# Statistics stage of a graph network: the sum of four terms on TensorE in place of three VectorE passes

**Trace summary.** One profiled execution on the slowest core, in us unless ns is written; L12 is line 12 of the kernel. 1 busy time (PEld: TensorE's weight loads), 2 busy tenths in 40 slices (PEclk: granted clock), 3 DMA queues, 4 the chain that ended last, 5 costly groups with the idle time before them and its releaser, 6 DMA issues. The chain is left out here.

```text
span 5463.9 us, 53653 instructions
## 1 busy us (share of the span) xinstructions
PE 2925.5 (54%) x12670; PEld 2005.6 (37%) x12670; DVE 3471.0 (64%) x7637; ACT 2665.3 (49%) x7036; POOL 3682.8 (67%) x3545
## 2 busy tenths in 40 slices
PE   1887779997999612234888555527665122220000
PEld 1555445564666412223655344415443011110000
DVE  5989878886777535453333355567777677774555
ACT  2888644443666424444555455565444455551000
POOL 1777577774777247775777677767775676636776
PEclk9888889997989755655555555555555555555555
DMA  1444312221332384432333355563443344432222
GB/s 57 137 140 141 101 51 67 70 65 58 98 97 93 131 279 102 101 93 82 102 105 104 90 128 127 131 212 106 122 123 111 118 139 143 137 121 73 75 75 71
DMA packets 589051, 597.81 MB, mean 109 GB/s; under 512 B 397982, under 2 KB 478269, under 8 KB 581584
## 3 DMA queue, kind: packets, MB, share of 16 engines
q1 hardware_dynamic: 475616, 490.61, 28.4%
q0 software_dynamic: 113136, 103.92, 8.3%
HBM read 270.84 MB, written 323.46 MB: 109 GB/s over the span
## 5 line engine op out<-in xcount | busy, mean ns | idle before, releaser
L844 PE MATMUL pa<-hj,hp 128*128 128x392 f32 x1568 | 564.1, 514 | 38.7 <-DVE hj L1083 38.5
L1618 POOL DMA_INDIRECT gx<-rows,meta x392 | 468.5, 1195 | 131.6 <-issue 118.9
L2470 POOL DMA_INDIRECT gx<-rows,meta x392 | 414.2, 1057 | 200.5 <-issue 110.7
L831 POOL DMA_INDIRECT gv<-tab_m,meta x392 | 433.3, 1105 | 161.5 <-issue 119.2
L1339 POOL DMA_INDIRECT xo<-x_rows,meta x392 | 400.4, 1021 | 194.6 <-issue 119.2
L530 POOL DMA_INDIRECT xg<-in_x_dram,meta x392 | 397.9, 1015 | 139.0 <-issue 109.8
L831 POOL DMA_INDIRECT gv<-tab_s,meta x392 | 408.7, 1043 | 119.7 <-issue 119.7
L2688 POOL DMA_INDIRECT gx<-rows,idx x392 | 389.7, 994 | 136.4 <-issue 121.5
L2215 POOL DMA_INDIRECT gx<-rows,meta x392 | 381.2, 972 | 139.4 <-issue 119.2
L1988 POOL DMA_INDIRECT gx<-rows,meta x392 | 380.8, 972 | 131.8 <-issue 119.2
L2481 PE MATMUL bnp<-hq,meta 128*1 128x128 f32 x784 | 173.1, 412 | 498.8 <-ACT hq L2529 498.8
(11 more groups left out here) (544 smaller groups left out, 8851.1 us busy)
## 6 DMA issues: line engine op xcount, KB each, us to landing
sums<-acc SPq DMA_DIRECT2D x49, 1024.0 KB, 4.0
rows<-o SPq DMA_DIRECT2D x168, 224.0 KB, 2.2
srow<-srcT_d SPq DMA_DIRECT2D x56, 448.0 KB, 4.4
erow<-encT_d SPq DMA_DIRECT2D x56, 448.0 KB, 5.3
rows<-o SPq DMA_DIRECT2D x56, 448.0 KB, 3.4
lx<-rows SPq DMA_DIRECT2D x112, 224.0 KB, 2.9
gx<-rows,meta POOLq DMA_INDIRECT x1568, 3.3
sums<-acc SPq DMA_DIRECT2D x112, 224.0 KB, 2.3
```

The lines of the kernel that those rows point to most:

```text
L831: pool.indirect_dma_start(out=gv[:, j:j + 1], out_offset=None, in_=tab_m if first else tab_s, in_offset=bass.IndirectOffsetOnAxis(ap=meta[ ...
L844: last = nc.tensor.matmul(pa[:, 0:T], hp[:, g % 2, t, :], hj[:, g % 2, t, :], start=False, stop=False)
L1618: pool.indirect_dma_start(out=gx[:, g % NB, t, :], out_offset=None, in_=T3s, in_offset=bass.IndirectOffsetOnAxis(ap=meta[:, j, SROW:SROW + ...
L2470: pool.indirect_dma_start(out=gx[:, c % NB, t, :], out_offset=None, in_=T4, in_offset=bass.IndirectOffsetOnAxis(ap=meta[:, c * GW + t, SRO ...
```

**Timings so far.**

- time, median of 3: 5453.12 us (5452.25 to 5454.95)
- the profiled execution: its own time: 5465.67 us
- its span: 5463.9 us
- mean granted TensorE clock: 0.65 of full speed
- VectorE busy: 3471.0 us (64% of the span)
- ScalarE busy: 2665.3 us (49%)
- GpSimd busy: 3682.8 us (67%)
- TensorE busy, matmuls: 2925.5 us (54%)
- the stage's gathers (first to last issue): 4254.6 to 4854.4 us
- the stage's VectorE running sums, first to last: 4276.8 to 4917.1 us

**Reference program.**

```python
z = h[src] + h[dst] + ef
mean = segment_sum(z, dst) / deg_safe
mean_sq = segment_sum(z * z, dst) / deg_safe
std = sqrt(relu(mean_sq - mean * mean) + EPS_STD)
mx = where(has_edge, segment_max(z, dst), 0.0)
mn = where(has_edge, segment_min(z, dst), 0.0)
agg = concatenate([mean, mx, mn, std], axis=1)
amp = agg * (log_deg / AVG_D)[:, None]
att = agg * (AVG_D / where(deg > 0, log_deg, 1.0))[:, None]
h_agg = concatenate([agg, amp, att], axis=1)
h_agg = where(has_edge, h_agg, 0.0)
hc = concatenate([h, h_agg], axis=1).reshape(N, 13, d).mean(axis=1)
out = (hc - hc.mean(axis=0)) / sqrt(hc.var(axis=0) + EPS_BN) * gamma + beta
```

**Change tried.** Before, `combined` made u = largest - (negated least), then u + 3 times the row, then u + mean in three VectorE passes over 128x512, the last two behind the pass that gives the variance. Now only the variance is left there. TensorE multiplies the rows by three times the identity, mean and largest by the identity and the negated least by minus the identity, all four accumulated into one PSUM bank (two banks in turn), as soon as the group's sums are there. `finished` reads that bank where it read u, and has to wait for it (`s_four`). On TensorE the four matmuls of a group stand ahead of the 8 batch matmuls of the group before.

```diff
@@ -2397,7 +2397,7 @@
             s_el = [own(f"pna_ef{k}") for k in range(NL)]
             s_so, s_ro = [own(f"pna_so{k}") for k in range(2)], [own(f"pna_ro{k}") for k in range(2)]
             s_tabs, s_z, s_msg, s_sum, s_m2, s_var, s_sd, s_res, s_hq, s_bn = (own(f"pna_{k}") for k in ("tabs", "z", "msg", "sum", "m2", "var", "sd", "res", "hq", "bn"))
-            s_mean = own("pna_mean")
+            s_mean, s_four, s_used = own("pna_mean"), own("pna_four_terms"), own("pna_terms_used")
             s_bc, s_bt, s_bs = own("pna_carry"), own("pna_carried"), own("pna_sums_in")
             s_rim = sem("pna_rim")
             W = 4 * D
@@ -2410,6 +2410,9 @@
                 m2 = sb("m2", [P, GW, D], F32, c1)
                 v = sb("v", [P, GW, D], F32, c1)
                 u = sb("u", [P, GW, D], F32, c1)
+                minus = sb("minus", [P, P], F32, c1)
+                three = sb("three", [P, P], F32, c1)
+                ups = ps("ups", [P, 2, 512], c1)
                 hq = sb("hq", [P, 2, GW, 2 * D], F32, c1)
                 a13 = sb("a13", [P, T], F32, c1)
                 ms = sb("ms", [P, GW, D], F32, c1)
@@ -2475,7 +2478,23 @@
                     def _(pe):
                         pe.wait_ge(s_tabs, 1)
                         nc.tensor.matmul(bnp[0:1, 0:2 * D], zc[:, :], ident[:, :], start=True, stop=False)
-                        for g in range(NW):
+
+                        def four_terms(g, a, xv, n):
+                            if g >= 2:
+                                pe.wait_ge(s_used, g - 1)
+                            o = ups[:, g % 2, 0:n * D]
+                            nc.tensor.matmul(o, three[:, :], xv, start=True, stop=False)
+                            for w, k in ((ident, 0), (ident, 2), (minus, 3)):
+                                last = nc.tensor.matmul(o, w[:, :], a[:, :, k * D:(k + 1) * D], start=False, stop=k == 3)
+                            last.then_inc(s_four, 1)
+
+                        for i in range(NW + 1):
+                            if i < NW:
+                                pe.wait_ge(s_sum, i + 1)
+                                four_terms(i, acc[:, i % 2, :, :], X[:, cols(i), :], GW)
+                            if i == 0:
+                                continue
+                            g = i - 1
                             pe.wait_ge(s_hq, g + 1)
                             for t in range(GW):
                                 last = nc.tensor.matmul(bnp[0:1, 0:2 * D], meta[:, g * GW + t, MEND:MEND + 1], hq[:, g % 2, t, :], start=False, stop=False)
@@ -2489,6 +2508,8 @@
                         for q in range(2):
                             last = nc.tensor.transpose(cps[:, q, 0:2 * D], ct[:, q, :], ident[:, :])
                         last.then_inc(s_bt, 1)
+                        pe.wait_ge(s_mean, 1)
+                        four_terms(NW, sB, XB[:, :, :], 1)
                         pe.wait_ge(s_hq, NW + 1)
                         nc.tensor.matmul(bnp[0:1, 0:2 * D], metaB[:, 0, MEND:MEND + 1], hq[:, NW % 2, 0, :], start=False, stop=False)
                         nc.tensor.matmul(bnp[0:1, 0:2 * D], zc[:, :], ident[:, :], start=False, stop=True).then_inc(s_bn, 1)
@@ -2544,6 +2565,8 @@
                     def _(dve):
                         V = nc.vector
                         V.memset(zc[:, :], 0.0)
+                        V.tensor_scalar(minus[:, :], ident[:, :], -1.0, None, ALU.mult)
+                        V.tensor_scalar(three[:, :], ident[:, :], 3.0, None, ALU.mult)
                         V.memset(acc[:, 1, GW - 1, 0:2 * D], 0.0)
                         V.memset(acc[:, 1, GW - 1, 2 * D:4 * D], -BIG)
                         V.tensor_scalar(a13[:, :], meta[:, :, AMP], 1.0 / 13, None, ALU.mult)
@@ -2562,6 +2585,7 @@
                             dve.wait_ge(s_msg, g + 1)
                             if g >= 2:
                                 dve.wait_ge(s_so[g % 2], g // 2 * 16)
+                                dve.wait_ge(s_four, g - 1)
                             for t in range(GW):
                                 j = g * GW + t
                                 prev = acc[:, g % 2, t - 1, :] if t else acc[:, (g + 1) % 2, GW - 1, :]
@@ -2572,18 +2596,14 @@
                             last.then_inc(s_sum, 1)
                             dve.drain()
 
-                        def combined(g, a, xv, n):
-                            V.tensor_tensor(u[:, 0:n, :], a[:, :, 2 * D:3 * D], a[:, :, 3 * D:4 * D], ALU.subtract)
+                        def variance(g, n):
                             dve.wait_ge(s_m2, g + 1)
                             V.tensor_tensor(v[:, 0:n, :], ms[:, 0:n, :], m2[:, 0:n, :], ALU.subtract).then_inc(s_var, 1)
-                            dve.drain()
-                            V.scalar_tensor_tensor(u[:, 0:n, :], xv, 3.0, u[:, 0:n, :], ALU.mult, ALU.add)
-                            dve.drain()
-                            V.tensor_tensor(u[:, 0:n, :], u[:, 0:n, :], a[:, :, 0:D], ALU.add)
 
                         def finished(g, amp, xv, n):
+                            dve.wait_ge(s_four, g + 1)
                             dve.wait_ge(s_sd, g + 1)
-                            V.tensor_tensor(u[:, 0:n, :], u[:, 0:n, :], v[:, 0:n, :], ALU.add)
+                            V.tensor_tensor(u[:, 0:n, :], ups[:, g % 2, 0:n * D].rearrange("p (t d) -> p t d", d=D), v[:, 0:n, :], ALU.add).then_inc(s_used, 1)
                             if g >= 2:
                                 dve.wait_ge(s_ro[g % 2], g // 2 * 16)
                                 dve.wait_ge(s_bn, g - 1)
@@ -2601,7 +2621,7 @@
                                 sums(i - 1)
                                 if i - 1 == NW - 1:
                                     dve.sem_inc(s_bc, 1)
-                                combined(i - 1, acc[:, (i - 1) % 2, :, :], X[:, cols(i - 1), :], GW)
+                                variance(i - 1, GW)
                             dve.drain()
 
                         V.memset(cr[:, 0, :], 0.0)
@@ -2621,7 +2641,7 @@
                         V.tensor_tensor(sB[:, 0, 2 * D:4 * D], sB[:, 0, 2 * D:4 * D], cps[:, 1, 0:2 * D], ALU.max)
                         dve.drain()
                         dve.sem_inc(s_mean, 1)
-                        combined(NW, sB, XB[:, :, :], 1)
+                        variance(NW, 1)
                         dve.drain()
                         finished(NW, aB[:, :], XB[:, :, :], 1)
                         dve.wait_ge(s_bn, NW + 1)
```

**After the run.** New time over old: 1.0044, so close to no change.

The changed kernel took 5481.16 us (median of 8 runs, 5469.38 to 5491.04) beside 5457.32 us (median of 8, 5452.25 to 5460.73) for the kernel before on the same chip: 1.0044 times as long, 95% interval 1.0035 to 1.0053. It is 24 us slower.

A forecast was written before the change was run, and what follows sets the result against it. VectorE's turn of 13.20 us was taken to set the pace. Matmuls of 5.5 us plus 0.5 us make 6.0 against 5.64 us: 49 x 0.4 = 20 us, plus some 1 us, giving 5474 us, between 5444 and 5522 us.

The forecast's parts named there:

- 20 us slower in the turns: Running sums to deviation pass: the four matmuls take 6.0 us against 5.64 us, 0.4 us more in each of 49 turns.
- 1 us at the stage's end: At the stage's end: transposes now queue behind the four matmuls, adding some 1 us.
- the 39 us: Deviation pass: without the VectorE passes it could start 0.8 us earlier, limited by ScalarE's square root; at best 49 x 0.8.
- the four at 5.5 us: Four added matmuls of 512 fp32 columns, starting cold each turn: 4.2 + 2.7 / 2 = 5.5 us.
- The 4.2 us: TensorE's burst in each turn: the granted clock rises from 0.50 to 1.00 some 4.2 us after its start.
- The 2.7 us of the sum: Four added matmuls: the part after the clock's rise, 2.7 us, halved in the sum 4.2 + 2.7 / 2.
- the 0.5 us of overheads: Around the four matmuls: first weight load, the pipeline's end and the semaphores, about 0.5 us together.
- It could have ended faster: Whole kernel: the case of a faster result, chance 0.20; earlier deviation passes give at best 39 us.

**Why the prediction was right, and where it was loose.**

The prediction was 5474 us, 20 us slower in the turns and 1 us at the stage's end. The changed kernel took 5481.16 us against 5457.32 us for the one before, 24 us more.

**Main cause.** TensorE's four fp32 matmuls of 512 columns now stand between a group's running sums and the pass that adds the deviation, and their burst starts at a granted clock of 0.50 in each turn (in all 49 windows of 1 us in which one starts): in the turn shown TensorE had idled for 5.84 us before it, and the clock had fallen in that time, at 4315.4 us, 3.5 us after the last matmul. It rose to 1.00 at 4322.3 us, 4.5 us into the burst, and the pass started 6.00 us after the sums in place of 5.64 us. The turn grew from 13.23 to 13.64 us, 48 turns by 20 us. With TensorE kept busy between the bursts the same kernel's clock in the stage was 0.95 in place of 0.75 and it took 5428.87 us, 52 us less and 28 us less than the kernel before: the start at 0.50 alone turns a gain into a loss.

**What the removed passes were worth.** The prediction said that two of three passes were exposed, 1.4 us, but that the square root on ScalarE would give back only 0.8 us a turn, 39 us in all. With passes and matmuls both left out the kernel took 5411.11 us, 45 us less, and the turn fell by 0.85 us, so the wait was named rightly and the 39 us were 6 us too few (the runs' interval is 38 to 56 us). Of 2.07 us of VectorE work, 1.2 us had been in the shadow of ScalarE.

**What the matmuls cost.** The prediction put the clock's rise 4.2 us into the burst, by the bursts of small matmuls (the batch sums) of before, the four at 5.5 us and the overheads at 0.5 us, 6.0 us together. The rise came at 4.5 us in the turn shown and at 4.6 us in the turns further on, and the pass started after 6.00 us. The mechanism is the one forecast; that the size fits so closely is partly luck. The 4.2 us is the later of the rises in two turns of the kernel before, and that kernel's clock stood at 0.50 through whole turns as well:

```profile
4325.00:4385.00 60.00, 16.00 (x73) 8.42 (x74) 47.51 (x111) 33.61 (x97) 46.89 (x44) 0.50 0.45 140
```

And where nothing waited for the four matmuls the rise came 5.8, 6.2 and 3.2 us into successive bursts. Nothing in the kernel before said that it would settle near 4.5 us. The 2.7 us of the sum, the work left at the rise had the clock stayed at 0.50, and the 0.5 us of overheads are the author's, and no run shows them. Twice the 3.57 us of eight small matmuls is 7.1 us, which leaves 2.9 us after 4.2 and gives 0.1 us more a turn. The runs showed 4.5 us up to the rise and 1.4 us after it, to the last matmul's end at 4323.70 us, and 0.1 us for the two hand-overs together (sums' end 4317.74, burst 4317.79; burst's end 4323.70, pass 4323.74). That the work of TensorE harms the others was tested apart: with the three passes kept and the four matmuls run beside them, unread, the kernel took 5456.94 us, ratio 0.9999 to the kernel before.

**It could have ended faster** if the clock stayed at 1.00 from turn to turn and the square root ended the wait: 39 us off the 5453 us of before, 5414 us. It didn't stay up by itself: in the turn shown the burst with the batch matmuls behind it leaves TensorE idle for 5.84 us, and the clock fell in that time. With five unread matmuls in the gap the kernel took 5428.87 us and not 5414, as the deviation pass still waited for TensorE in 16 of 49 turns; in one of these the clock fell 0.2 us before the burst's start, in another 0.8 us into the burst.

**What missed.** The 1 us at the stage's end, where the transposes queue behind the last four, isn't there: from the start of the last whole-group pass of `finished` to the next stage's first gather it is 4936.9 - 4924.2 = 12.7 us before and 4951.9 - 4939.7 = 12.2 us after. And the turns explain 20 of the 24 us. From the stage's first addition to the next stage's first gather the two profiled executions take 4936.9 - 4265.7 = 671.2 us before and 4951.9 - 4261.5 = 690.4 us after, 19.2 us more. The other 5 us aren't placed by these two traces; the times' interval is 19 to 29 us, so 19.2 us lies just within it, and the profiled execution of the kernel before was 8 us above that kernel's median (5465.67 us). The changed kernel's times spread over 22 us, those of the kernel before over 8 us.

**Reading PSUM** was given no price, rightly: the pass takes 0.69 us with an operand in PSUM and took 0.68 us from SBUF. So 0.01 us is lost by it for this fp32 addition of two tensors of 128x512.

**What to carry to other kernels.**

Work moved from VectorE to TensorE has to be priced as latency between the instruction that releases it and the one that waits for it, at the clock that TensorE has at that moment: here a granted clock of 0.50 for 4.5 of the burst's 5.9 us, after 5.84 us in which TensorE idled. Look first at what else ends the same wait: with ScalarE's square root there, three passes of 2.07 us were worth 0.85 us. The four matmuls end before the square root at a clock of 1.00 (the pass 4.80 us after the burst's start, released by the square root) and after it when they start at 0.50 (6.00 us after the sums, released by the last matmul). Unread work for TensorE in the gap gained 52 us here, and a turn at 1.00 throughout took 12.44 us against 12.38 us without any sum.

**What the runs showed of the hardware that wasn't expected.**

The time at which the clock rises within a burst isn't a constant of the burst. With the four matmuls run but unread, in turns of 13.22 us, it rose 5.8, 6.2 and 3.2 us into successive bursts. Where the deviation pass waits for the burst, the turn's length depends on the rise, and the turns drew to one length: 13.65 us with four matmuls, the rise 4.6 us into the burst, and 13.66 us with five, the rise 2.9 us into it. So in a quiet turn a matmul more of 512 columns cost nothing, and not the 0.86 us that one takes at 1.00.

The price is that the rise can also come late. In 6 of 48 turns with five matmuls it came 5.9 to 6.2 us into the burst, the turn was 15.4 to 15.7 us long, and the next ones took about 14.4, 14.1 and 13.9 us; nearly all of the 0.44 us that the average turn grew by comes from these. Each of the six bursts came after running sums that ended late, with TensorE idle for 5.97 to 6.26 us before it, where the others from the third group on had 5.84 to 5.90 us, except one (at 4322.55 us) that came after 5.97 us too, with the rise 2.9 us into it. With four matmuls such a delay never made a turn longer than 13.84 us. What sets the time of the rise was not tested.

The clock can also fall while TensorE is busy: with five unread matmuls in each gap it fell 0.8 us into a burst that had followed 2.4 us of idle time.
